# Row fills of stage three moved out of its norm, and unused identity products in the third and fourth norms

## The chip, the cores and the metric

The kernel runs on all 8 cores of one Trainium2 chip. Each core takes 2 of the 16 sequences (4 tiles of 128 tokens by 128 features) and works alone: no core waits for another. The time of a run is that of its slowest core, in microseconds (us).

## The reference, cut to what matters

A block of four stages, each with a norm ahead of it and a gated addition to x behind it:

```python
x = x + tanh(g_xattn[0]) * L0_xattn(layernorm(x), ctx, ...)   # 16 heads, 1601 keys
x = x + tanh(g_ffn[0])   * L0_ffn(layernorm(x), ...)          # 8 experts, the best 2
x = x + tanh(g_xattn[1]) * L1_xattn(layernorm(x), ctx, ...)   # 1 head, 1601 keys
x = x + tanh(g_ffn[1])   * L1_ffn(layernorm(x), ...)          # 2 transformer layers
```

The change lies in the norms of the third and the fourth stage and in the attention of the third:

```python
query = x @ Wq + bq;  key = ctx @ Wk + bk;  value = ctx @ Wv + bv
weights = softmax(query @ key.T / sqrt(128));  attended = weights @ value
```

## The kernel before, in words

Every stage is one block of instructions per engine, and the order inside a block is written out by hand with semaphores. A block ends with a barrier of all engines: no engine starts the next block before the last one has finished its own. The profile puts the wait for it down to the line of the `with` (L98, L111).

**Norms.** `layer_norm` (L104) is one such block, and the stages hang work of their own into it: `before` runs ahead on each engine, `beside` behind. VectorE takes the statistics of the four tiles (L131 to L143), GpSimd the power of -0.5 (L172), VectorE applies it (L151). In the third norm ("ln3") TensorE then turns the four normed tiles (L187) and ScalarE copies them out to `x_normed_T` (L200). In the fourth ("ln4") the normed tiles go back into x, and TensorE has nothing to do.

**The third stage.** Wk and Wq are folded into one weight, so that the scores are the folded queries against the context itself. Ahead of the norm TensorE turns the weights and the first 5 of 8 pieces of the context (L1306); behind it come the sixth piece, the folded queries (L1383) and the last pieces. ScalarE and VectorE split each piece into a high and a low part (L1318, L1323) and the queries too (L1403, L1395). GpSimd sets the bias row of the context's parts: ones in the high part of the first sequence ahead of the norm (L1359), and, after it has waited for `x_normed_T`, the other three rows of 1601 elements (L1374) and the ones row of the two `oT` tiles (L1376). TensorE waits for these ("cleared") at the head of `stage_three`'s own block. That block walks over 4 tiles of queries T: scores against 4 chunks of keys (3 products each, L1475 to L1477), the exponentials on ScalarE (L1523), the turning of the weights (L1468), the values (L1496) and the output (L1484, L1487). Tiles 0 and 1 belong to the first sequence, 2 and 3 to the second; `oT` is read first when T is 2.

**The fourth stage.** After the fourth norm's barrier GpSimd clears four parts of the arena (L1815) that ScalarE waits for; TensorE turns x (L1861), ScalarE and VectorE split it (L1952 to L2040), TensorE projects it (L1867 to L1869), ScalarE copies each projection out (L1987), and GpSimd and VectorE turn it by the rotary tables (L1825, L2048, L2049).

**Unused products.** `keep_warm` (L55) issues products of the 128x128 identity with itself into a PSUM bank that nobody reads. The kernel before calls it in the first norm (18 and 8 products), behind stage one (16) and in stage two (8).

Of the kernel before, what the change touches and what calls it, by code (L numbers as in the profile page):

```python
# [12 lines left out]
F32 = mybir.dt.float32  # L13
# [9 lines left out]
B = B_ALL // CORES  # L23
NT = B * S // P
TB = S // P
NK, DC = 1601, 96
# [74 lines left out]
        return self.ctx.enter_context(self.nc.Block())  # L101


def layer_norm(k, tag, in_place=False, before=None, beside=None):  # L104

    nc = k.nc  # L110
    with ExitStack() as ctx:  # L111

        s = Scope(nc, ctx, tag, cleared=tag == "ln2")
        stats = s.sb("stats", [P, NT, 6])
        names = ("mean", "half_sum", "spread", "square", "half_var", "var", "power", "rstd")
        mean, half_sum, spread, square, half_var, var, power, rstd = (s.sb(n, [P, NT]) for n in names)
        xn = k.x if in_place else s.sb("xn", [P, NT, D])
        G = 4
        turned = [s.ps(f"turned{i}", [P, BANK]) for i in range(min(2, NT // G))]
        step, var_done, root_done, power_set, xn_done, turned_full, turned_free, kept = (  # L120
            s.sem(n) for n in ("step", "var_done", "root_done", "power_set", "xn_done", "turned_full", "turned_free", "kept"))
        first = before(s) if before else {}
        more = beside(s, (turned_free, NT // G)) if beside else {}
        block = s.block()

        @block.vector
        def _(dve):
            if "vector" in first:
                first["vector"](dve)
            for t in range(NT):  # L130
                dve.bn_stats(stats[:, t, :], k.x[:, t, :]).then_inc(step, 1)  # L131

            dve.wait_ge(step, NT)
            me, ve, mo, vo = (stats[:, :, i] for i in (1, 2, 4, 5))
            dve.tensor_tensor(half_sum[:], me, mo, ALU.add).then_inc(step, 1)
            dve.tensor_tensor(spread[:], me, mo, ALU.subtract).then_inc(step, 1)
            dve.tensor_tensor(var[:], ve, vo, ALU.add).then_inc(step, 1)
            dve.wait_ge(step, NT + 3)
            dve.tensor_scalar(mean[:], half_sum[:], 0.5, None, ALU.mult).then_inc(step, 1)
            dve.tensor_scalar(half_var[:], var[:], 1.0 / D, LN_EPS, ALU.mult, ALU.add).then_inc(step, 1)  # L140
            dve.tensor_tensor(square[:], spread[:], spread[:], ALU.mult).then_inc(step, 1)
            dve.wait_ge(step, NT + 6)
            dve.scalar_tensor_tensor(out=var[:], in0=square[:], scalar=0.25, in1=half_var[:], op0=ALU.mult,  # L143
                                     op1=ALU.add).then_inc(var_done, 1)
            if "meanwhile" in more:
                more["meanwhile"](dve)
            dve.wait_ge(root_done, 1)
            if in_place:
                dve.wait_ge(kept, 1)
            for t in range(NT):  # L150
                ins = dve.tensor_scalar(xn[:, t, :], k.x[:, t, :], mean[:, t:t + 1], rstd[:, t:t + 1], ALU.subtract, ALU.mult)  # L151
                if t % G == G - 1:
                    ins.then_inc(xn_done, 1)
            if "vector" in more:
                more["vector"](dve)

        @block.sync
        def _(sp):
            if "sync" in first:
                first["sync"](sp)  # L160
            if "sync" in more:
                more["sync"](sp)

        @block.gpsimd
        def _(pool):
            if "gpsimd" in first:
                first["gpsimd"](pool)
            pool.memset(power[:], -0.5).then_inc(power_set, 1)  # L168

            pool.wait_ge(power_set, 1)  # L170
            pool.wait_ge(var_done, 1)
            pool.tensor_tensor(rstd[:], var[:], power[:], ALU.pow).then_inc(root_done, 1)  # L172
            if "gpsimd" in more:

                pool.wait_ge(root_done, 1)
                more["gpsimd"](pool)

        @block.tensor
        def _(pe):
            if "tensor" in first:  # L180
                first["tensor"](pe)
            for g in range(0 if in_place else NT // G):
                pe.wait_ge(xn_done, g + 1)
                if g >= 2:
                    pe.wait_ge(turned_free, g - 1)
                for j in range(G):
                    mm = pe.transpose(turned[g % 2][:, j * P:(j + 1) * P], xn[:, g * G + j, :], k.ident[:])  # L187
                mm.then_inc(turned_full, 1)
            if "tensor" in more:
                more["tensor"](pe)  # L190

        @block.scalar
        def _(act):
            if "scalar" in first:
                first["scalar"](act)
            if in_place:
                act.copy(k.xnT[:], k.x[:].rearrange("p t d -> p (t d)")).then_inc(kept, 1)
            for g in range(0 if in_place else NT // G):
                act.wait_ge(turned_full, g + 1)
                act.copy(k.xnT[:, g * BANK:(g + 1) * BANK], turned[g % 2][:]).then_inc(turned_free, 1)  # L200
            if "scalar" in more:
                more["scalar"](act)
# [1040 lines left out]
DA = DC + 1  # L1243


class FoldedAttention:
# [117 lines left out]
    def folded_queries(self, s, normed):  # L1364

        qk_ps = s.ps("qk_ps", [P, BANK])
        qk_full, qk_hi_done = s.sem("qk_full"), s.sem("qk_hi_done")
        FILLS, EARLY, AHEAD = len(self.FILLS), 2, 4
        between, after = range(self.TURN_BANKS, self.TURN_BANKS + EARLY), range(self.TURN_BANKS + EARLY, FILLS)

        def gpsimd(pool):
            pool.wait_ge(*normed)
            for part, one in ((self.ctxT[0][1], 0.0), (self.ctxT[1][0], 1.0), (self.ctxT[1][1], 0.0)):
                pool.memset(part[DC:DA, 0:NK].bitcast(F32), one)  # L1374
            for oT in self.oT:
                ins = pool.memset(oT[DC:DA, :], 1.0)  # L1376
            ins.then_inc(self.e["cleared"], 1)

        def tensor(pe):
            self.turn(pe, between[0])  # L1380
            pe.wait_ge(*normed)
            pe.wait_ge(self.folded_done, 1)
            pe.matmul(qk_ps[0:DA, :], self.folded[:], self.k.xnT[:], start=True, stop=True).then_inc(qk_full, 1)  # L1383
            for f in (*between[1:], *after):
                self.turn(pe, f)

        def meanwhile(dve):
            for f in range(EARLY):
                self.low(dve, f)

        def vector(dve):
            for f in range(EARLY, EARLY + AHEAD):
                self.low(dve, f)
            dve.wait_ge(qk_hi_done, 1)
            dve.scalar_tensor_tensor(out=self.qk[1][:], in0=qk_ps[0:DA, :], scalar=self.folded_bias[:, 0:1], in1=self.qk[0][:].bitcast(F32),  # L1395
                                     op0=ALU.add, op1=ALU.subtract)
            for f in range(EARLY + AHEAD, FILLS):
                self.low(dve, f)

        def scalar(act):  # L1400
            self.high(act, between[0])
            act.wait_ge(qk_full, 1)
            act.activation(self.qk[0][:], qk_ps[0:DA, :], ACT.Identity, bias=self.folded_bias[:, 0:1]).then_inc(qk_hi_done, 1)  # L1403
            for f in (*between[1:], *after):
                self.high(act, f)

        return {"gpsimd": gpsimd, "tensor": tensor, "scalar": scalar, "vector": vector, "meanwhile": meanwhile}


def stage_three(k, f):  # L1410
# [4 lines left out]
    with ExitStack() as ctx:  # L1415
        s = Scope(nc, ctx, "a3")
        f.make_room(s)
        oT = f.oT
        layer_norm(k, "ln3", before=f.first_columns, beside=f.folded_queries)
        probs = [s.sb(f"probs{i}", [P, NK]) for i in range(2)]  # L1420
        probsT = [s.sb(f"probsT{i}", [P, KT, P]) for i in range(2)]
# [12 lines left out]
        block = s.block()  # L1434
# [24 lines left out]
        def _(pe):  # L1459
# [36 lines left out]
                    mm = pe.matmul(o_ps[:, 0:DC], probsT[T % 2][0:m, t, :], f.ctx_rows[T // TB][0:m, t, :], start=(t == 0), stop=(t == KT - 1))  # L1496
                mm.then_inc(o_full, 1)

            pe.wait_ge(f.e["cleared"], 1)
            for T in range(NT + 2):  # L1500
                for c in range(KCH):
                    if 1 <= T <= NT:
                        turn_weights(T - 1, c)
                    if T < NT:
                        scores(T, c)
                    if T >= 2:
                        end(T - 2, c)
                if 1 <= T <= NT:
                    values(T - 1)

        @block.scalar
        def _(act):
# [695 lines left out]
```

## Time and profile before

| | |
|---|---|
| runs | 503.49, 506.55, 508.94 us; median 506.55 us |
| profiled execution | 504.41 us; its slowest core spans 502.6 us |
| cores | 494.6 to 502.6 us |
| busy on that core | PE 425.1 us (85%), DVE 323.9 (64%), ACT 276.6 (55%), POOL 139.2 (28%) |
| chain that ended last | PE 15%, DVE 6%, ACT 5%, POOL 3% of the span; the rest further back |

PE is TensorE, PEld its weight loads, DVE VectorE, ACT ScalarE, POOL GpSimd. The page and the views below are of the slowest core, core 4, unless another is named; times count from the start of that core's span. "PEclk" is the granted TensorE clock as a share of 2.4 GHz: 1.00 is the upper of its two levels, 0.50 the lower one, 1.2 GHz. The share of busy time is a mean over four stages with different limits, so the stretch around each edit is read by itself.

### The profile page before, as it was taken

The page shows a single profiled execution, that of the slowest core. Times are in us where ns is not written, and L with a number is a line of the kernel's source. Part 1 is how long each engine was busy: PE and PEld are TensorE (multiplying, and loading weights), DVE is VectorE, ACT ScalarE, POOL GpSimd, SP SyncE. Part 2 cuts the span into 40 slices and gives each one's busy share as a digit, 9 for nine tenths or more (in the row PEclk, how much of TensorE's full clock was granted, in tenths as well). Part 3 has the DMA queues.
Part 4 walks back from the last instruction along what each step waited for, and adds up shares of the span by engine and source line. Part 5 has one row for each costly group of instructions (what it writes and reads, how often), then busy time and mean ns, then how long its engine had stood idle before and what let it go on. Part 6 is the DMA issues. An engine that isn't in the chain of part 4 may idle for free. (4 is left out here: it accounts for less than half of the span.)

```text
span 502.6 us, 8831 instructions; the slowest of 8 cores (494.6 to 502.6 us)
## 1 busy us (share of the span) xinstructions
PE 425.1 (85%) x3259; PEld 296.7 (59%) x3259; DVE 323.9 (64%) x729; ACT 276.6 (55%) x532; POOL 139.2 (28%) x185
## 2 busy tenths in 40 slices
PE   7997999999899999888989858957469987377986
PEld 7336555555455543567878747945347776255875
DVE  5377588999699960175657464636966535995435
ACT  2462578778577879444434244425356645449543
POOL 4349626415302000050000050005752011781000
PEclk9795799999799999989999997985789999679999
DMA  6222525325213200085000000000000000000000
GB/s 96 82 53 54 90 63 112 68 73 126 55 22 67 90 26 1 1 207 162 26 1 2 0 2 0 2 1 1 0 0 1 2 1 1 0 0 1 2 2 21
DMA packets 20956, 19.02 MB, mean 38 GB/s; under 512 B 13199, under 2 KB 18376, under 8 KB 20914
## 3 DMA queue, kind: packets, MB, share of 16 engines
q1 hardware_dynamic: 17202, 12.06, 9.6%
q0 software_dynamic: 3712, 6.41, 6.3%
q8 instruction: 26, 0.43, 0.4%
q14 instruction: 16, 0.13, 0.1%
HBM read 11.84 MB, written 0.79 MB: 25 GB/s over the span
## 5 line engine op out<-in xcount | busy, mean ns | idle before, releaser
L915 DVE TENSOR_REDUCE a1m_maxima<-a1m_side 128x1 f32<-128x512 f32 (+1 forms) x208 | 126.3, 665 | 22.9 <-PE a1m_side L681 22.4
L857 ACT ACTIVATE a1m_probs<-a1m_score 128x1024 f32<-128x1024 f32 (+1 forms) x104 | 106.2, 1024 | 30.7 <-PE a1m_score L744 30.1
L681 PE MATMUL a1m_side<-a_k,a_q 64*128 64x512 f32 (+1 forms) x256 | 77.5, 432 | 2.7 <-DMA a_k<-a_k_lo 2.1
L744 PE MATMUL a1m_score<-a_q,a_k 64*128 64x256 f32 (+1 forms) x416 | 74.4, 313 | 0.0
L775 PE MATMUL a1m_o<-a1m_probs,a_v 128*9 128x256 f32 (+1 forms) x832 | 65.4, 386 | 2.8 <-ACT a1m_oT L864 1.3
L681 PEld LDWEIGHTS a1m_side<-a_k,a_q 64*128 64x128 f32 x256 | 39.7, 196 | 46.4 <-issue 23.8
L744 PEld LDWEIGHTS a1m_score<-a_q,a_k 64*128 64x128 f32 (+1 forms) x416 | 47.3, 185 | 7.9 <-issue 7.8
L2001 ACT ACTIVATE arena<-tr_score,tr_bias_s,tr_q_factor_s 128x128 f32<-128x128 f32 (+1 forms) x64 | 30.2, 509 | 2.8 <-DVE tr_bias_s L2077 2.7
L345 POOL DMA_DIRECT2D a_k<-a_k_hi x28 | 14.3, 519 | 61.0 <-ACT a1m_shift_rows L832 55.9
L1825 POOL TENSOR_TENSOR tr_part_a_s<-tr_qk_rows_s,t_rot_a 128x512 f32<-128x512 f32 x16 | 24.0, 1519 | 18.5 <-ACT tr_qk_rows_s L1987 15.5
L168 POOL MEMSET ln_power<- 128x4 f32 x4 | 0.4, 104 | 95.6 <-POOLq L98 95.5
L1188 ACT ACTIVATE m_silu<-ln_h 128x512 f32<-128x512 f32 (+1 forms) x24 | 14.4, 598 | 22.8 <-PE ln_h L1158 22.8
L775 PEld LDWEIGHTS a1m_o<-a1m_probs,a_v 128*9 128x9 f32 (+1 forms) x832 | 12.4, 88 | 20.6 <-ACT a1m_probs L857 5.7
L1911 PE MATMUL tr_work<-tr_v_s,tr_rotated_s 128*128 128x64 f32 x192 | 22.7, 275 | 1.5 <-ACT tr_rotated_s L1959 1.5
L1911 PEld LDWEIGHTS tr_work<-tr_v_s,tr_rotated_s 128*128 128x128 f32 x192 | 22.1, 192 | 2.4 <-issue 1.2
L1170 PE MATMUL ln_y<-m_w3T,m_hid 128*128 128x128 f32 (+1 forms) x192 | 22.6, 274 | 0.0
L1201 DVE TENSOR_TENSOR m_hid<-m_silu,ln_h 128x512 f32<-128x512 f32 (+1 forms) x24 | 16.4, 685 | 9.5 <-PE ln_h L1158 8.9
L1170 PEld LDWEIGHTS ln_y<-m_w3T,m_hid 128*128 128x128 f32 (+1 forms) x192 | 22.1, 191 | 0.2
L1877 PE MATMUL tr_work<-identity,tr_rotated_s 128*128 128x128 f32 x32 | 6.1, 325 | 18.1 <-DVE tr_rotated_s L2056 18.1
L1837 POOL TENSOR_TENSOR tr_rstd_s<-tr_var_s,t_minus_half 128x2 f32<-128x2 f32 x4 | 2.8, 696 | 65.8 <-DVE tr_var_s L2113 65.8
L2074 DVE TENSOR_REDUCE tr_neg_top_s<-tr_score 128x4 f32<-128x768 f32 (+1 forms) x12 | 12.5, 1044 | 9.6 <-PE tr_score L1893 9.6
L1208 DVE SCALAR_TENSOR_TENSOR x_tokens<-ln_y,m_gate,x_tokens 128x128 f32<-128x128 f32 x32 | 9.0, 343 | 14.9 <-PE ln_y L1170 14.9
(320 smaller groups left out, 930.5 us busy)
## 6 DMA issues: line engine op xcount, KB each, us to landing
arena<-in_L_ffn_W_dram POOLq DMA_DIRECT2D x16, 128.0 KB, 4.1
t_wqkv<-in_L_ffn_wqkv_dram SPq DMA_DIRECT2D x2, 768.0 KB
a_k<-a_k_hi SPq DMA_DIRECT2D x28, 50.0 KB
a_k<-a_k_hi POOLq DMA_DIRECT2D x28, 50.0 KB, 2.5
a_k<-a_k_lo POOLq DMA_DIRECT2D x28, 50.0 KB, 3.3
a_k<-a_k_lo SPq DMA_DIRECT2D x28, 50.0 KB
expert_w<-in_L_ffn_W_dram SPq DMA_DIRECT2D x1, 1364.0 KB, 7.8
a_ctx<-in_ctx_dram SPq DMA_DIRECT2D x2, 576.0 KB
```

Source lines behind the costliest of these rows:

```text
L345: eng.dma_start(self.k4[slot][HALF * i + at:HALF * i + at + HD1, pair, :].bitcast(F32), src[row:row + HD1, :].bitcast(F32)).then_inc(self. ...
L681: mm = pe.matmul(side[bank][:, j * width:(j + 1) * width], q4[b][rows, h0 // 2 + p, qt * P:(qt + 1) * P], k4[n % SLOTS][rows, p, at:at + w ...
L744: return pe.matmul(score_ps[step % 2][0:n, cols], k4[g % SLOTS][rows, p, t * P:t * P + n], q4[b][rows, h0 // 2 + p, :], start=True, stop=True)
L775: mm = pe.matmul(o_ps[QUAD * j:QUAD * j + HD1 + 1, 0:S], v9[b][0:n, t, h0 + j, :], probs[step % NPB][0:n, at:at + S], start=(t == 0), stop ...
L857: act.activation(probs[step % NPB][0:n, :], score_ps[step % 2][0:n, :], ACT.Exp, scale=float(HD1) ** -0.5).then_inc(probs_done, 1)
L915: dve.tensor_reduce(to, from_, X, ALU.max).then_inc(max_done, 1)
L1170: mm = pe.matmul(y[e % 2][:, t * D:(t + 1) * D], hid[e % 2][0:h, c, t * P:(t + 1) * P], self.w3T[0:h, e, c, :], start=(c == 0), stop=(c == ...
L1188: act.activation(silu[u % 2][0:h, :], h1[u % 2][0:h, :], ACT.Silu).then_inc(self.silu_done, 1)
L1201: dve.tensor_tensor(hid[e % 2][0:h, c, :], silu[u % 2][0:h, :], h2[u % 2][0:h, :], ALU.mult).then_inc(self.hid_done, 1)
L1825: pool.tensor_tensor(by_head(q.part_a[j % 2]), by_head(q.qk_rows[j]), w.rot_a[l][:, t, part, :].unsqueeze(1).broadcast_to([P, H4, HD4]), A ...
L1911: mm = pe.matmul(to[:, h * HD4:(h + 1) * HD4], q.pT[f % 2][:, i * (j + 1) + kt, :], q.v[:, kt, h * HD4:(h + 1) * HD4], start=(kt == 0), st ...
L2001: ins = act.activation(q.probs[j][:, to:to + keys], q.score[:, at:at + keys], ACT.Exp, bias=q.bias[j][:, i:i + 1], scale=q.q_factor[:, t, ...
```

## The change

Three rows of fills leave the gpsimd program of the third norm for a new gpsimd program in `stage_three`'s block, behind the barrier; "cleared" then counts the two rows of the second sequence, and TensorE waits for them when T reaches 2. `layer_norm` gets a call of `keep_warm` on TensorE, between what a stage hangs in ahead and the wait for the normed tiles: 12 products in the third norm, 38 in the fourth, none in the others.

```diff
+WARM_IN_NORM = {"ln3": 12, "ln4": 38}
...
             if "tensor" in first:
                 first["tensor"](pe)
+            k.keep_warm(pe, turned[0], WARM_IN_NORM.get(tag, 0))
             for g in range(0 if in_place else NT // G):
                 pe.wait_ge(xn_done, g + 1)
...
         def gpsimd(pool):
             pool.wait_ge(*normed)
-            for part, one in ((self.ctxT[0][1], 0.0), (self.ctxT[1][0], 1.0), (self.ctxT[1][1], 0.0)):
-                pool.memset(part[DC:DA, 0:NK].bitcast(F32), one)
-            for oT in self.oT:
-                ins = pool.memset(oT[DC:DA, :], 1.0)
-            ins.then_inc(self.e["cleared"], 1)
+            pool.memset(self.ctxT[0][1][DC:DA, 0:NK].bitcast(F32), 0.0)
...
-            pe.wait_ge(f.e["cleared"], 1)
             for T in range(NT + 2):
+                if T == TB:
+                    pe.wait_ge(f.e["cleared"], B)
...
+        @block.gpsimd
+        def _(pool):
+            for oT in f.oT:
+                pool.memset(oT[DC:DA, :], 1.0)
+            for part, one in zip(f.ctxT[1], (1.0, 0.0)):
+                pool.memset(part[DC:DA, 0:NK].bitcast(F32), one).then_inc(f.e["cleared"], 1)
```

## Rows read from the trace of the kernel before

**Rows 1.** The cores: span and mean granted TensorE clock of each.

```profile
core 0: 501.9 us, clock 0.925
core 4: 502.6 us, clock 0.922
core 6: 502.4 us, clock 0.922
```

**Rows 2.** Timeline, POOL and DVE, end of norm three: start, us, engine, line, instruction [idle].

```profile
298.07 1.43 POOL L1374 MEMSET a_ctxT_lo<- 1x1601 f32 x1
299.44 0.35 POOL L1376 MEMSET a_oT<- 1x128 f32 x2
...
297.77 0.81 DVE L1323 TENSOR_TENSOR a_ctxT_lo<-ln_turn,a_ctxT_hi 96x512 fp32r<-96x512 f32 x2
```

**Rows 3.** Timeline of PE, norm three and the first scores behind it.

```profile
290.85 1.55 PE L1306 MATMUL ln_turn<-identity,f_ctx 128*96 128x128 f32 x13
293.92 0.66 PE L187 MATMUL ln_turned<-identity,ln_xn 128*128 128x128 f32 x4 [1.51 <-DVE ln_xn L151]
...
300.14 0.47 PE L1475 MATMUL a_score<-a_ctxT_hi,a_qk_lo 97*128 97x512 f32 x1 [3.29 <-PEq L111]
```

**Rows 4.** Timeline of PE, the first call of keep_warm in norm one (18 products).

```profile
1.53 5.91 PE L58 MATMUL ln_early<-identity 128*128 128x128 f32 x36 [1.53 <-POOL identity L373]
```

**Rows 5.** Stretches of keep_warm's line alone: stretch, length, busy PE, PEld, PEclk, DMA.

```profile
1.40:4.90 3.50, 3.37 (x16) 3.37 (x17) 1.00 0.72 168
```

**Rows 6.** Timeline by engine, norm four and the start of stage four.

```profile
336.48 0.87 DVE L131 BATCH_NORM_STATS2 ln_stats<-x_tokens 128x6 f32<-128x128 f32 x4 [1.24 <-PEq L98]
339.44 1.11 DVE L151 TENSOR_SCALAR x_tokens<-x_tokens,ln_mean,ln_rstd 128x128 f32<-128x128 f32 x4 [1.20 <-POOL ln_rstd L172]
341.03 1.08 PE L1861 MATMUL tr_work<-identity,x_tokens 128*128 128x128 f32 x4 [6.18 <-PEq L111]
342.08 0.37 ACT L1952 CAST t_hT_hi<-tr_work 64x256 fp32r<-64x256 f32 x1 [5.00 <-POOL arena L1815]
343.87 0.80 PE L1867 MATMUL tr_work<-t_wqkv_hi,t_hT_lo 128*128 128x512 f32 x1 [1.75 <-DVE t_hT_lo L2040]
345.56 0.59 ACT L1987 COPY tr_qk_rows_s<-tr_work 128x512 f32<-128x512 f32 x1 [1.97 <-PE tr_work L1869]
346.29 7.41 POOL L1825 TENSOR_TENSOR tr_part_a_s<-tr_qk_rows_s,t_rot_a 128x512 f32<-128x512 f32 x5 [4.39 <-ACT tr_qk_rows_s L1987]
350.11 0.40 PE L1867 MATMUL tr_work<-t_wqkv_hi,t_hT_lo 128*128 128x512 f32 x1
350.34 0.40 PE L1868 MATMUL tr_work<-t_wqkv_lo,t_hT_hi 128*128 128x512 f32 x1
```

**Rows 7.** Stretches of core 4: length, busy (instructions) of each engine, PEclk, DMA.

```profile
300.10:302.00 1.90, 1.86 (x8) 1.59 (x9) 0.89 (x2) 0.00 (x0) 0.00 (x0) 0.98 0.04 9
302.00:308.70 6.70, 5.27 (x19) 4.36 (x19) 2.86 (x6) 3.00 (x9) 0.00 (x0) 0.50 0.00 0
336.40:341.00 4.60, 0.00 (x0) 0.00 (x1) 2.77 (x15) 0.62 (x1) 1.29 (x3) 0.50 0.01 2
346.20:349.70 3.50, 3.50 (x10) 2.76 (x9) 3.50 (x5) 3.34 (x6) 3.41 (x3) 0.50 0.00 0
```

**Rows 8.** The same view of core 6: norm three, then the start of stage three's block.

```profile
289.20:291.20 2.00, 2.00 (x11) 1.53 (x9) 1.91 (x6) 1.31 (x4) 1.13 (x2) 0.50 0.02 4
291.20:291.80 0.60, 0.01 (x1) 0.00 (x0) 0.60 (x4) 0.55 (x1) 0.00 (x0) 0.50 0.00 0
291.80:296.00 4.20, 4.19 (x13) 2.66 (x14) 1.98 (x4) 1.53 (x4) 2.32 (x2) 0.50 0.00 0
299.40:309.60 10.20, 8.76 (x30) 7.18 (x29) 4.84 (x9) 3.00 (x9) 0.00 (x0) 0.50 0.01 2
```

**Rows 9.** The same view of core 7, from its first scores in stage three's block.

```profile
292.90:294.70 1.80, 1.80 (x8) 1.50 (x9) 0.89 (x2) 0.00 (x0) 0.00 (x0) 1.00 0.03 9
294.90:301.50 6.60, 5.16 (x19) 4.25 (x18) 2.66 (x6) 3.00 (x9) 0.00 (x0) 0.50 0.00 0
```

## The prediction

> **What bounds the kernel now.** I read the cores first [rows 1]: cores 4, 6 and 0 end within 0.7 us of each other, so a loss on any of the three shows in the time, and a gain must reach all three. Then, on core 4, the timelines around the edits. In norm three [rows 2], POOL fills rows until 299.79 (299.44 + 0.35), VectorE is done at 298.58 (297.77 + 0.81), and TensorE starts its scores at 300.14 [rows 3], 0.35 after POOL: POOL ends that norm, with VectorE 1.21 us behind it. In norm four [rows 6] TensorE waits 6.18 us; VectorE begins at 336.48 and ends at 340.55 (339.44 + 1.11), and TensorE follows at 341.03, 0.48 later. So the room for unused work is 1.51 us in norm three, the idle time ahead of the turning of the normed tiles [rows 3], and some 4.1 us in norm four. Last, the stretches [rows 7]: the granted clock falls to its lower level at about 302, although the scores have begun, and is low again through norm four up to 349.7.
>
> **The price of one product.** Norm one shows it [rows 4]: 18 calls leave 36 records, so each call is two passes. 16 of them take 3.37 us [rows 5], 0.211 each; the other 20 take (5.91 - 3.37 - 0.27 for the drain of the last)/20 = 0.113. The clock column prints 1.00 over both; I go by the pace, since 0.21 to 0.27 is also what one of the four records of L1861 takes at a granted 0.50 [rows 6, 7]. A product costs 0.226 us at the upper level and 0.422 at the lower.
>
> **Norm three.** The three rows and two tiles that leave ln3 take the POOL end off the path: -1.21. The one row left starts with `x_normed_T` as before and ends some 3 us ahead of VectorE. The fills in the new block (two of 0.18 and two of 1.43, 3.2 us from its start) are waited for at T = 2. A tile T is about a quarter of 336 - 300 us, so T = 2 comes over 10 us later: nothing is late, and nothing else is queued on POOL there. Of VectorE's early work beside them, the maxima read PSUM. I take 0 for the fills, bounds 0 and +0.4 (a fill of 1.43 us held against one small operation).
>
> The 12 products stand behind the 13 records that begin at 290.85; the next slot is at 290.85 + 13 x 0.113 = 292.3. 24 records x 0.113 = 2.71 end at 295.0, where the turning stood ready at 293.92: +1.1. Queued behind it are the copy, the folded queries (L1383), their split and VectorE's last two pieces, so VectorE ends at 299.7 instead of 298.58, and the scores start 0.1 earlier than before, not 1.2. The products spend what POOL gives back.
>
> On core 6 the clock falls before they start [rows 8], and its idle time is only 0.60 us. 24 records cost between 2.7 and 24 x 0.211 = 5.1. The products are dense there, so I expect the clock back within the norm, after some 7 of them at the lower level: 7 x 0.211 + 17 x 0.113 = 3.4, or +2.8. Of the 4.20 us at 0.50 that follow, about 1.4 come back at the upper level, and POOL's lead there was 0.3: the scores start about 1.1 later.
>
> **Does the clock then hold in stage three?** On core 7 the scores had run 1.95 us at full rate before the clock fell all the same [rows 9]; on core 4 1.8. After the change core 4 has 1.9 to 2.0 when its clock would fall: I take no gain there, and keep the bounds: nothing, or half of the 5.27 us of TensorE work in that dip [rows 7], -2.6. On core 6 half of 8.76 [rows 8], -4.4. A later start could also lengthen a dip, by up to 0.8 there.
>
> **Norm four.** The 38 products are 76 records from about 336.4, with the clock already low [rows 7]. As in norm one I take 16 at the lower level: 16 x 0.211 + 60 x 0.113 = 10.15 us; bounds 76 x 0.113 = 8.6 and 76 x 0.211 = 16.0. They end at 336.4 - 0.1 + 10.15 + 0.17 (drain) = 346.6; with the barrier's 0.48, L1861 starts at 347.1 instead of 341.03: +6.1. Everything in stage four stands behind that barrier. What comes back is the warm clock. The turning of x gains nothing, because ScalarE waits for POOL's clearing of the arena [rows 6], which moves with the barrier. The first projection takes 1.69 us from 343.87 to ScalarE's copy at 345.56; at the upper level its three products stand 0.23 apart (350.11, 350.34) and the last takes 0.40, so 2 x 0.23 + 0.40 + 0.05 = 0.91: -0.8. From then on POOL runs five rotary products back to back for 7.41 us [rows 6], so a faster TensorE returns no more.
>
> **The sum.** -0.1 + 6.1 - 0.8 = +5.2 on core 4; on core 6 the later start adds up to 1 more, or its dip goes. The profiled execution, 504.41 us, is 1.8 above its span and 2.1 below the median of the three runs; I add the sum to the median: 506.55 + 5.2 = 511.8. A change of 1%, 5.1 us, is what a measurement of this kernel can tell from none, and the forecast, slower, stands at that bound.
>
> The Trainium skill (TensorE: Matmul & The Clock Gate, Back-to-back issue gap) puts a sustained pair of weight load and product with 128 columns at about 81 ns. By it 38 products would be an estimated 3.1 us, inside the 4.1 us of room, and the sum would turn negative. Norm one speaks against that [rows 4]: 18 such calls took 5.91 us, at least 226 ns each. The rival that goes this way is the second below, worked out from rows.
>
> **Rivals.**
> 1. Not slower: the clock holds through stage three on all of cores 0, 4 and 6, because TensorE is busy where it idled in norm three. For it: on core 6 products replace idle time and slow work. Against: the idle time of some 3 us between the last work of norm three and the scores stays, and core 7 [rows 9]. It decides if the clock is still at 1.00 when the first weights are turned. Core 4: +5.2 - 2.6 = +2.6; core 6: +6.3 - 4.4 = +1.9; the slowest gives some 509. Chance 0.27.
> 2. Faster: a product costs one record. Then 12 x 0.113 = 1.36 fits into 1.51, 38 x 0.113 = 4.3 into about 4.1, POOL's 1.21 and the projection's 0.8 are kept, a dip perhaps too: -2.0 to -4.6, or 502 to 504.6. That the unused products are dropped ahead of the chip would come to about the same (-1.2). Against both: [rows 4], where products that nobody reads ran, two records each. Chance 0.06.
> 3. Slower still: the clock comes back late in norm four. With 32 records at the lower level, 32 x 0.211 + 44 x 0.113 = 11.7, 1.6 more; and with core 6's later start and a dip that stays, 514 to 515. Chance 0.13.
>
> **How the numbers follow.** My forecast has 0.54: +3.8 to +6.8, the lower end with a clock that comes back early in norm four (8.6 instead of 10.15), the upper with core 6 as slowest. About 0.31 of it lies over 5.1. Slower by over 1%: 0.31 + 0.13 = 0.44. Within 1%: 0.23 + 0.27 = 0.50. Faster: 0.06. The range 507.5 to 515.0 takes in the forecast, the first rival and most of the third; it leaves out the second and the far ends.
>
> **What would show it.** In the profile after: 24 records of L58 ahead of L187 and 76 in norm four; L187's start some 1.1 us later against the norm's start, and VectorE, not POOL, last before the barrier; the fills beside the first scores with nobody waiting; L1861 some 10.5 us behind L131 instead of 4.55; the first projection at 0.23 per product. I am wrong if a call leaves one record, if L1861 does not move, or if stage three's dip is gone on the slowest cores.

## The result and the profile after

The changed kernel took 518.16 us, median of 4 runs (515.94 to 527.06), beside 505.02 us for the kernel before: a ratio of 1.0231 [1.0161, 1.0300]. Two repeats put it lower, 1.0115 [1.0035, 1.0195] and 1.0101 [1.0041, 1.0161]. The ratios and the pool leave out runs in which one die was slower as a whole and runs over 1.5% above the fastest of their kernel; figures over the cores of all runs leave out the first kind alone. Pooled, 12 runs of the changed kernel have a mean of 512.8 us, and the 48 of the kernel before in the later measurements 506.4: it is slower by 6.4 us, 1.3%. The mean core, over 18 runs of the changed kernel and 80 of the kernel before, went from 500.0 to 505.0 us.

The cores of the profiled run, 515.94 us:

```profile
core 0: 498.9 us, clock 0.956
core 1: 508.4 us, clock 0.943
core 2: 506.3 us, clock 0.943
core 3: 499.9 us, clock 0.956
core 4: 502.7 us, clock 0.946
core 5: 505.6 us, clock 0.949
core 6: 507.2 us, clock 0.933
core 7: 514.2 us, clock 0.920
```

Core 7 is 5.8 us behind the next, where three had stood within 0.7 us of each other [rows 1]. So there are two questions: what the edits did on every core, and what core 7 did besides. First the edits, in the timeline of core 4 (start, us, engine, line, instruction, idle time ahead); behind the edits the line numbers are 3 to 8 higher than before:

```profile
286.07 2.84 PE L58 MATMUL ln_turned<-identity 128*128 128x128 f32 x24
288.75 0.60 PE L191 MATMUL ln_turned<-identity,ln_xn 128*128 128x128 f32 x4
290.10 1.43 POOL L1377 MEMSET a_ctxT_lo<- 1x1601 f32 x1 [3.57 <-ACT x_normed_T L204]
292.55 0.81 DVE L1327 TENSOR_TENSOR a_ctxT_lo<-ln_turn,a_ctxT_hi 96x512 fp32r<-96x512 f32 x2
293.63 0.35 POOL L1515 MEMSET a_oT<- 1x128 f32 x2 [2.11 <-POOLq L114]
293.68 0.47 PE L1475 MATMUL a_score<-a_ctxT_hi,a_qk_lo 97*128 97x512 f32 x1 [2.06 <-PEq L114]
...
329.36 10.35 PE L58 MATMUL ln_turned<-identity 128*128 128x128 f32 x76 [1.64 <-PEq L98]
329.36 0.87 DVE L134 BATCH_NORM_STATS2 ln_stats<-x_tokens 128x6 f32<-128x128 f32 x4 [1.25 <-PEq L98]
340.16 0.63 PE L1869 MATMUL tr_work<-identity,x_tokens 128*128 128x128 f32 x4 [0.45 <-PEq L114]
343.00 0.50 PE L1875 MATMUL tr_work<-t_wqkv_hi,t_hT_lo 128*128 128x512 f32 x1 [2.21 <-DVE t_hT_lo L2048]
344.18 0.58 ACT L1995 COPY tr_qk_rows_s<-tr_work 128x512 f32<-128x512 f32 x1 [1.46 <-PE tr_work L1877]
```

24 and 76 records: two per product. In norm three POOL's single row ends at 291.53 and VectorE at 293.36, so VectorE is now last before the barrier, and the normed tiles no longer wait for VectorE but stand behind the products, where they had waited 1.51 us [rows 3]. In norm four the products outlast VectorE by far: the turning of x begins 10.80 us behind the first statistics, where it was 4.55 [rows 6]. The stretches of core 4 (length, busy time and count of PE, PEld, DVE, ACT, POOL, then PEclk and DMA) show the granted clock (a dip, below, is a stretch at its lower level):

```profile
294.50:299.60 5.10, 3.44 (x21) 2.92 (x20) 3.36 (x7) 2.41 (x8) 2.24 (x2) 0.97 0.00 0
299.60:303.00 3.40, 3.40 (x14) 2.75 (x12) 1.75 (x3) 0.58 (x1) 0.00 (x0) 0.55 0.00 0
303.00:305.00 2.00, 2.00 (x20) 2.00 (x19) 1.21 (x5) 1.06 (x4) 0.00 (x0) 1.00 0.00 0
...
330.00:333.00 3.00, 3.00 (x17) 3.00 (x16) 1.69 (x12) 0.00 (x0) 1.02 (x1) 0.50 0.01 3
333.00:338.00 5.00, 5.00 (x45) 5.00 (x45) 0.44 (x2) 0.00 (x0) 0.00 (x0) 0.96 0.00 0
338.00:341.00 3.00, 2.34 (x20) 1.94 (x18) 0.00 (x0) 0.00 (x0) 1.03 (x4) 1.00 0.00 0
```

The scores and the first weights run at the upper level, and the stretch at 0.55 that follows is 3.4 us long; before, the clock fell during the scores and stayed low for 6.7 us [rows 7]. In norm four it comes back to the upper level at about 333, and the other products run at full pace.

The same cuts on all eight cores, in us: each number is the time between the first instructions of two places, averaged over the cores of a profile (over three profiles for the kernels before and after). "Scores" is from the first turning of weights in norm three to the first scores, "block" from there to norm four's statistics, "turning" from there to the turning of x, "rotary" from there to POOL's first rotary product, "rest" from there to the end; "the four" is the sum of the four before it.

| kernel | scores | block | turning | rotary | the four | rest |
|---|---|---|---|---|---|---|
| before | 10.77 | 37.19 | 4.55 | 5.26 | 57.8 | 156.50 |
| after | 10.71 | 35.28 | 10.81 | 5.03 | 61.8 | 157.06 |
| fills_only | 10.02 | 36.88 | 4.55 | 5.26 | 56.7 | 158.16 |
| norm3_fills | 10.86 | 35.11 | 4.55 | 5.26 | 55.8 | 157.25 |
| norm4_only | 10.72 | 37.70 | 11.26 | 4.77 | 64.4 | 157.76 |
| one_pass | 9.42 | 36.32 | 6.37 | 4.62 | 56.7 | 159.21 |
| bridge | 10.43 | 35.30 | 4.56 | 5.25 | 55.5 | 156.32 |
| six_and_seven | 9.45 | 34.29 | 4.55 | 5.26 | 53.6 | 157.13 |
| fitted | 9.76 | 34.89 | 4.65 | 5.14 | 54.4 | 156.39 |
| six_and_seven_again | 9.60 | 36.68 | 6.23 | 4.66 | 57.2 | 157.67 |

The touched stretches lose 4.0 us: nothing in norm three, a gain of 1.9 in stage three's block, a loss of 6.3 in norm four, and 0.2 back at the first projection. The block takes 34.1 us where no dip touches it: on 11 of 24 cores after, on none before, where it takes 35.7 to 39.0.

Core 7 is another matter. Its touched stretches take 60.9 us, below the mean, and its loss lies mostly in the first stage, whose code is unchanged: it reaches norm two after 218.3 us, core 0 after 205.3. Two of its stretches there:

```profile
core 7: us, PE busy (x) PEld busy (x) DVE busy (x) ACT busy (x) POOL busy (x), PEclk, DMA share, GB/s
39.80:73.90 34.10, 31.02 (x118) 18.53 (x116) 19.56 (x29) 11.96 (x20) 21.60 (x26) 0.50 0.34 70
74.00:100.00 26.00, 25.82 (x288) 14.44 (x288) 22.42 (x45) 20.04 (x23) 8.31 (x13) 1.00 0.29 67
```

Core 4 of the kernel before has the same dip, half as long:

```profile
39.10:56.20 17.10, 14.54 (x59) 10.43 (x59) 11.67 (x18) 4.25 (x9) 15.37 (x17) 0.50 0.23 49
```

### The profile page after: what moved, and what is told of

It is laid out like the page before. It is cut to its first block and busy times, and to the rows that moved or that the text cites. A ratio compares the mean times of both kernels' runs of the same rounds, so it can differ in the third digit from the quotient of the medians.

```text
span 514.2 us, 9031 instructions; the slowest of 8 cores (498.9 to 514.2 us)
## 1 busy us (share of the span) xinstructions
PE 441.2 (86%) x3359; PEld 310.0 (60%) x3359; DVE 324.6 (63%) x729; ACT 277.3 (54%) x532; POOL 139.2 (27%) x185
## 5 line engine op out<-in xcount | busy, mean ns | idle before, releaser
L685 PE MATMUL a1m_side<-a_k,a_q 64*128 64x512 f32 (+1 forms) x256 | 78.7, 442 | 1.7 <-DMA a_k<-a_k_lo 1.6
L1205 DVE TENSOR_TENSOR m_hid<-m_silu,ln_h 128x512 f32<-128x512 f32 (+1 forms) x24 | 16.4, 684 | 11.4 <-PE ln_h L1162 10.8
```

The source lines that it names most:

```text
L685: mm = pe.matmul(side[bank][:, j * width:(j + 1) * width], q4[b][rows, h0 // 2 + p, qt * P:(qt + 1) * P], k4[n % SLOTS][rows, p, at:at + w ...
L1205: dve.tensor_tensor(hid[e % 2][0:h, c, :], silu[u % 2][0:h, :], h2[u % 2][0:h, :], ALU.mult).then_inc(self.hid_done, 1)
```

## The experiments

Three accounts were to be told apart: that the edits act each in its own stretch, with the sizes of the table (A); that the change slows stage one too, as core 7 suggested (B); and that both sets of products lose time and their losses add (C).

**again_before, again_after: both kernels as they are, a second time.**

> The kernel before once more. Theory A (the two edits act only from the third norm to the first rotary products of stage four, some 4.5 us on the mean of the cores; what the slowest core lost beyond that is chance in stage one, whose clock differs from run to run): the time from the start to the second norm again spreads over the cores, and in some runs a core of this kernel too needs 215 us or more for it; ratio 1.00. Theory B (the added instructions also slow stages one and two, whose code is the same): this kernel stays at 203 to 214 us there on all cores, as in its first profile.

> The changed kernel once more. Theory A: the stretch from norm three to the first rotary product is again 60 to 66 us (57.7 before on the mean of the cores), stage one lies within the spread of the kernel before, the mean over the cores' spans is 4 to 5 us above the kernel before and the ratio of the slowest core 1.008 to 1.013. Theory B: stage one is again longer by 3 us or more on the mean of the cores, and the ratio 1.02 or more.

The kernel before against itself gave 1.0049 [0.9986, 1.0112], the kernel after 1.0115 [1.0035, 1.0195]. Its stretches repeat: 10.65, 35.18, 10.67 and 5.08 us, as A had it. No core was as late in stage one as core 7 had been (214.0 at most), and the time fell with it. About half of the first measurement's 2.3% did not come back. But in the profile of the kernel before no core needed 215 us for the way to norm two either (213.7 at most): the late core that A expected of it was not seen there.

**fills_only: the move of the fills without any product.**

```diff
-WARM_IN_NORM = {"ln3": 12, "ln4": 38}
+WARM_IN_NORM = {}
```

> Only the fills are moved; no product is added. Both theories: TensorE starts its scores at VectorE's end, 1.2 us earlier on cores whose clock is up in norm three and 0.3 where it is down. Theory A: the stretch from norm three to the first rotary product falls from 57.7 to 55.5 to 57.4 on the mean of the cores, ratio 0.994 to 1.000. A rival on the clock: an earlier start keeps the clock up through stage three's first tile, and up to 2.6 us more come back. Theory B says nothing here but for stage one: equal to the kernel before.

1.0004 [0.9945, 1.0063]. Where the clock is up in norm three, the scores start 9.29 us behind its beginning instead of 10.52, which is the 1.2 us that POOL had held. It doesn't reach the end, because the dip of stage three stays. Timeline of core 7:

```profile
285.71 0.66 PE L191 MATMUL ln_turned<-identity,ln_xn 128*128 128x128 f32 x4 [1.50 <-DVE ln_xn L154]
290.70 0.47 PE L1475 MATMUL a_score<-a_ctxT_hi,a_qk_lo 97*128 97x512 f32 x1 [2.06 <-PEq L114]
291.56 0.63 PE L1475 MATMUL a_score<-a_ctxT_hi,a_qk_lo 97*128 97x512 f32 x1
296.24 1.12 PE L1468 MATMUL a_turn<-identity,a_probs 128*128 128x128 f32 x4 [1.44 <-ACT a_probs L1531]
```

A good mark of the clock is the time from the first scores (L1475) to the first weights (L1468). It is 4.2 us where the clock stays up over it, and longer where it falls meanwhile: 296.24 - 290.70 = 5.54 here, with 0.63 us instead of 0.39 from the second product on. It is long on 6 of 8 cores of this kernel, on 23 of 24 in the three profiles of the kernel before, and on 6 of 24 after.

**norm3_fills: the fills and the 12 products, nothing in norm four.**

```diff
-WARM_IN_NORM = {"ln3": 12, "ln4": 38}
+WARM_IN_NORM = {"ln3": 12}
```

> The changed kernel without the products of the fourth norm. Theory A: norm three to the scores 10.3 where the clock is up and 11.9 where it is down, as in the changed kernel; stage three's block 34.1 to 37.9, 35.3 on the mean (37.2 before); fourth norm 4.55. Norm three to the first rotary product 55.8 on the mean of the cores, 2.0 less than before; ratio 0.993 to 0.999. Rival C: 1.003 or more.

0.9966 [0.9921, 1.0011]: not slower, which C needed. On cores with the clock up the scores start after 10.24 us, the gain of the fills spent, and the block shrinks as in the changed kernel. Its mark is long on one core of eight. The block takes 34.1 us on four cores and 35.7 on three, where the clock dips behind the first weights. Timeline of core 1, and that core's whole block:

```profile
288.21 2.84 PE L58 MATMUL ln_turned<-identity 128*128 128x128 f32 x24
290.89 0.60 PE L191 MATMUL ln_turned<-identity,ln_xn 128*128 128x128 f32 x4
295.82 0.47 PE L1475 MATMUL a_score<-a_ctxT_hi,a_qk_lo 97*128 97x512 f32 x1 [2.06 <-PEq L114]
334.50 1.08 PE L1869 MATMUL tr_work<-identity,x_tokens 128*128 128x128 f32 x4 [6.18 <-PEq L114]
```

```profile
295.90:330.00 34.10, 29.67 (x216) 26.38 (x216) 17.80 (x45) 13.87 (x45) 3.07 (x5) 0.99 0.00 1
```

**norm4_only: the kernel before with the 38 products in norm four.**

```diff
+            k.keep_warm(pe, turned[0], {"ln4": 38}.get(tag, 0))
             for g in range(0 if in_place else NT // G):
```

> The kernel before with the 38 products of the fourth norm alone; fills and third norm as before. Theory A: all of the loss is here. From the fourth norm's first statistics to the first turning of x 10.5 to 12.1 us instead of 4.55, 0 to 0.7 back until the first rotary product; norm three and stage three as before (10.8 and 37.2 on the mean of the cores); the mean over the cores' spans +5.5 to +6.5, ratio 1.010 to 1.016. Rival C (the products of norm three and the fills cost time as well, and the two norms' losses add): this kernel loses clearly less than the changed one, ratio under 1.008.

Its four runs took 509.84 to 532.97 us and give no ratio. The stretch is clear all the same: 11.26 us instead of 4.55, 10.69 to 12.09 by core. C, by which this kernel would lose clearly less than the changed one, does not hold: its four stretches take 64.4 us, those of the changed kernel 61.8. Core 4, where the clock came back late:

```profile
330.74 0.87 DVE L131 BATCH_NORM_STATS2 ln_stats<-x_tokens 128x6 f32<-128x128 f32 x4 [1.24 <-PEq L98]
330.74 11.60 PE L58 MATMUL ln_turned<-identity 128*128 128x128 f32 x76 [1.63 <-PEq L98]
342.78 0.63 PE L1862 MATMUL tr_work<-identity,x_tokens 128*128 128x128 f32 x4 [0.45 <-PEq L111]
```

The block stays long (37.70), so the gain there belongs to norm three's edits.

**one_pass: each product as a transpose of the identity, one record instead of two.**

```diff
-            k.keep_warm(pe, turned[0], WARM_IN_NORM.get(tag, 0))
+            for i in range(WARM_IN_NORM.get(tag, 0)):
+                pe.transpose(turned[0][:, 0:P], k.ident[:], k.ident[:])
```

> As the changed kernel, but each unused product is a transpose of the identity, which leaves one record instead of two; all else is the same. Theory A: 12 records x 0.113 = 1.36 us fit into the 1.5 us of room in norm three, so the scores start 1.0 to 1.2 us earlier than before; 38 records in norm four, 16 of them at the lower clock, take 5.9 us for 4.1 of room, so the first turning of x comes 1 to 2 us later and the first projection gives 0.8 back. The stretch from norm three to the first rotary product is 55 to 58 us, ratio 0.99 to 1.00. Theory B (added instructions slow the early stages): stage one as long as in the changed kernel, ratio above 1.01.

1.0259 [1.0117, 1.0401], where A had 0.99 to 1.00; but it comes from a single run, whose core 1 was in stage one until 219.96 us. The ratio settles nothing, the stretches do. Core 4:

```profile
284.35 1.47 PE L186 MATMUL ln_turned<-identity 128*128 128x128 f32 x12
286.02 0.66 PE L192 MATMUL ln_turned<-identity,ln_xn 128*128 128x128 f32 x4 [0.20 <-DVE ln_xn L154]
328.92 6.01 PE L186 MATMUL ln_turned<-identity 128*128 128x128 f32 x38 [1.64 <-PEq L98]
335.38 0.63 PE L1870 MATMUL tr_work<-identity,x_tokens 128*128 128x128 f32 x4 [0.45 <-PEq L114]
```

With half the records norm three has room for them (the normed tiles wait again, 0.20 us), and norm four loses 1.8 us instead of 6.3. The price is per record. But with half the records ahead of the scores the mark is long on 5 of 8 cores.

**after_third: the changed kernel again, with more runs.**

> The changed kernel a third time, for the spread of its runs: the first measurement gave a ratio of 1.023, the second 1.0115, with intervals that overlap. Theory A: from norm three to the first rotary product 61 to 63 us again, the mean over cores and runs some 5 to 6 us above the kernel before beside it, ratio 1.008 to 1.015, stage one's mean within 2 us of the kernel before. Theory B (stages one and two are slowed too): ratio 1.018 or more, stage one's mean 3 us or more above.

1.0101 [1.0041, 1.0161]; stretches 10.60, 35.27, 10.71 and 5.07 us. Core 2 was in stage one until 217.95 us.

**bridge: fills_only, with 7 products behind the folded queries, into the bank of the turned weights.**

```diff
-        weights_ps = s.ps("weights", [P, BANK])
+        weights_ps = self.weights_ps = s.ps("weights", [P, BANK])
...
+            self.k.keep_warm(pe, self.weights_ps, 7)
```

> The fills are moved, no product stands ahead of the norm's wait or in the fourth norm; 7 products (14 records, 1.6 us) stand at the end of the third norm's TensorE program instead, in the idle time between its last turning and the barrier. If it is that idle time ahead of the scores that loses the clock in stage three, its block takes 34.1 us on all cores (37.2 before, 36.9 with the fills alone), norm three to the scores 9.3 to 11, and the whole stretch to the first rotary product 53.5 to 55; ratio 0.990 to 0.997. If what was done ahead of the turning decides, as the 12 products would have it, stage three's block stays at 36 to 38 on at least half of the cores, and the stretch at 56 to 57.

0.9981 [0.9912, 1.0050]. The mark is short on all 8 cores. On cores 0 and 6, with the clock up, the 14 records cost nothing (scores after 9.29 us, block 34.1, first rotary product after 53.2); on the six others they run at the lower level and hold the barrier, scores after 10.8, and a dip behind the first weights leaves the block at 35.7. Neither of the two expectations is met: seven products in the idle time ahead of the scores are enough for the mark, but not for the whole block. Core 4 and core 6:

```profile
290.48 2.58 PE L58 MATMUL ln_weights<-identity 128*128 128x128 f32 x14
...
291.06 1.78 PE L58 MATMUL ln_weights<-identity 128*128 128x128 f32 x14
```

**six_and_seven: bridge, with 6 products in norm three, so that the clock is up for the seven.**

```diff
-WARM_IN_NORM = {}
+WARM_IN_NORM = {"ln3": 6}
```

> Fills moved; 6 products ahead of the third norm's wait (12 records, 1.36 us for 1.5 of room where the clock is up), 7 at the end of the norm's TensorE program, none in the fourth norm. If both idle times of that norm count for the clock, stage three's block takes 34.1 us on most cores and norm three to the scores 9.3 to 10.8: 53.2 to 55 us to the first rotary product (57.8 before, 55.5 with the 7 alone), ratio 0.988 to 0.997. If the 7 alone do what can be done, 55 to 56 as with them.

0.9967 [0.9914, 1.0019]. Six products fit into the idle time: the normed tiles still wait 0.16 us. Seven of 8 cores run norm three in 9.29 us and the block in 34.1, with the clock at 1.00 throughout, and reach the first rotary product after 53.2 us. Core 4:

```profile
288.83 1.50 PE L58 MATMUL ln_turned<-identity 128*128 128x128 f32 x12
290.50 0.66 PE L191 MATMUL ln_turned<-identity,ln_xn 128*128 128x128 f32 x4 [0.16 <-DVE ln_xn L154]
293.26 1.78 PE L58 MATMUL ln_weights<-identity 128*128 128x128 f32 x14
```

```profile
294.70:328.80 34.10, 30.07 (x220) 26.64 (x218) 18.18 (x46) 13.83 (x44) 3.10 (x4) 1.00 0.00 1
```

The six runs that count have a mean of 503.7 us, the lowest of all, but beside the kernel before the interval holds no change.

**fitted: 6 products in norm three, 4 behind the queries, 10 in norm four.**

```diff
-WARM_IN_NORM = {"ln3": 6}
+WARM_IN_NORM = {"ln3": 6, "ln4": 10}
...
-            self.k.keep_warm(pe, self.weights_ps, 7)
+            self.k.keep_warm(pe, self.weights_ps, 4)
```

> Fills moved; 6 products ahead of the third norm's wait, 4 at its end, 10 in the fourth norm. 10 products are 20 records: 16 at 0.213 and 4 at 0.112 make 3.9 us for some 4.1 of room, so the first turning of x comes 4.55 to 4.8 us behind the first statistics (10.7 with 38 products, 6.4 with 38 records of one pass). If the clock then stays up to the first projection, 0.7 us come back there (4.58 instead of 5.26); if it has fallen again by then, nothing. Norm three to the first rotary product 52.6 to 55.5 us, ratio 0.987 to 0.997.

0.9996 [0.9904, 1.0087]. Ten products in norm four nearly fit: L1870 comes after 4.55 to 5.15 us by core, and 0.1 us is lost and 0.1 returned on the mean core. They buy nothing, and this interval does not show the gain of 0.3 to 1.3% that was expected.

**before_look: the kernel before, one profile.**

> The kernel before, one more profile, for stage one alone. Theory A: its time to the second norm lies between 203 and 220 us on the eight cores, with the mean within 2 us of 208.7, and with enough cores one above 214 shows. Theory B: none above 214, in three profiles of this kernel, where the changed ones show 7 of 72.

507.98 us; stretches 10.71, 37.26, 4.55 and 5.26. No core came to norm two after 211.9 us, as B had it. But the long dip is there: 27.3 us on core 3. The other line is the latest core of after_third, core 2, with the same length of dip and the same 86 products in it:

```profile
43.00:70.30 27.30, 24.14 (x86) 13.19 (x86) 14.56 (x22) 10.28 (x17) 13.94 (x22) 0.50 0.33 70
...
43.70:71.00 27.30, 24.05 (x86) 13.18 (x86) 14.55 (x22) 10.26 (x17) 14.02 (x22) 0.50 0.37 70
```

**six_and_seven_again: not the kernel that its expectation names.** It was meant as a repeat of six_and_seven. The kernel that ran has 6 products in norm three and 17 in norm four, and none behind the queries:

```diff
-WARM_IN_NORM = {"ln3": 12, "ln4": 38}
+WARM_IN_NORM = {"ln3": 6, "ln4": 17}
```

> Six products in norm three and seven behind its queries, a second time. If the stretch from norm three to the first rotary product is what counts, it is 53.2 us on most cores (57.8 before) and 56.0 where the clock is down ahead of the six; the mean core then ends some 4 us earlier and the slowest core 2 to 4 us earlier, a ratio of 0.992 to 0.997. If stage one's spread hides it, the same stretches are seen and the ratio is 0.997 to 1.003. If extra products anywhere slow stage one, some core passes norm two later than 214 us, which none of 24 cores of the kernel before did in three profiles.

1.0017 [0.9971, 1.0064]. So the expectation was not tested, and six_and_seven stands on one profile and six runs. What ran tells something else. Six products without the seven do not hold the clock: the mark is long on 6 of 8 cores, and the block is back at 36.7 us. Two stretches of core 2, from its first scores on:

```profile
297.00:299.00 2.00, 2.00 (x6) 1.60 (x6) 0.69 (x1) 0.00 (x0) 2.00 (x4) 0.59 0.00 0
299.00:305.00 6.00, 4.56 (x16) 3.64 (x16) 2.42 (x6) 2.42 (x8) 0.90 (x1) 0.50 0.00 0
```

And 34 records in norm four move L1869 by 1.7 us (6.23 instead of 4.55) and return 0.7 at the projection, where the clock stays up on seven cores.

## Why the prediction was right and wrong

It said 511.8 us, slower, at the bound of what can be told; the measurement said 518.16, outside the range.

- **The price of a product, two records**: right. 24 and 76 records, and one_pass halves the cost. The page of the Trainium skill that was weighed there (TensorE: Matmul & The Clock Gate, Back-to-back issue gap) gives about 81 ns for a pair with 128 columns; the 24 records of core 4 take (2.84 - 0.27)/23 = 0.112 us each, so the measurement decides against it. The second rival, which went that way, is out.
- **Norm three**: right. Turning +1.0 us with the clock up (5.31 behind norm three's start instead of 4.30), scores 0.3 earlier (10.24 instead of 10.52; forecast 0.1); with the clock down +2.65, forecast +2.8, and scores 11.9 instead of 11.0 to 11.3. The fills cost nothing, and alone they give the 1.2 us.
- **"I take no gain there"**, stage three's clock: wrong, by 1.9 us. The step that failed is the reason against the first rival, that "the idle time of some 3 us between the last work of norm three and the scores stays". The prediction's own terms, a turning 1.1 later and scores 0.1 earlier, cut it by 1.2: it is 2.06 us now. That alone does not do it (fills_only has the same 2.06 us, and its mark stays long on 6 of 8 cores), nor do six products, or 12 transposes, with it; the 12 products with the fills do (the mark is long on only 6 of 24 cores, and on 1 of 8 in norm3_fills). The point from which that rival was to decide, the first weights at the upper level, is met on 20 of 24 cores (0.66 us for four; 1.11 on 22 of 24 before). As that rival stood, the clock up through the block on all of cores 0, 4 and 6, it did not come: in the first profile their blocks take 34.1, 35.7 and 37.9 us. Core 7, the slowest, has no dip there (34.1), which the prediction had named as a sign of being wrong. The 12 products without the move of the fills were not run, so how much of it is the fills' stays open.
- **Norm four, +6.1**: right, +6.26 (the stretch takes 10.54 to 12.08 by core). The cores near 12 are those of the third rival; two of eight in the first profile.
- **Warm clock at the first projection, -0.8**: mostly wrong, -0.24. Where the clock is still up the stretch falls from 5.26 to 4.58, 0.7 us, but that is so on 2 of 24 cores, those that waited some 12 us; on 13 it is down again when the projection comes, and the stretch is 5.26 as before; on the other 9 it falls during the projection (4.68 to 4.89).
- **Nothing later**: wrong by 0.6 us. The rest grows from 156.5 to 157.1, by a further stretch at the lower level on some cores: the same 9, with 157.8 to 160.5, while the other 15 have 156.1 to 156.5.
- **The sum**, +5.2 on core 4: the two misses nearly cancel, and the stretches give -0.1 - 1.9 + 6.3 - 0.2 + 0.6 = +4.7 on the mean core. The sum was near, two of its steps were not.
- **"I add the sum to the median of the three runs"**: this is the step that put the time outside the range. It takes the rest of the slowest core as fixed. The slowest cores of the two profiles, core 7 after and core 4 before, are 11.5 us apart, and of these only 4.3 are the touched stretches (60.9 and 56.7 us): 4.9 are the way to norm two (218.3 and 213.4), 2.2 the way from there to norm three (78.4 and 76.2), both in unchanged code, and 0.1 the rest. Over 24 cores of each kernel, the way to norm two, in unchanged code, takes 203 to 214 us before and 203 to 218 after, and the slowest core of eight sets the time. The first measurement had drawn such a core; the repeats, 510.79 and 515.70 us, lie at the range's middle and just above its end. So that the first measurement fell outside the range is in part bad luck, but the range had no term for it.

Does the change itself make stage one slower (B)? The means do not show it: 208.4 and 208.9 us, a difference of 0.5 with a 95% interval of 2.0 either side. In the profiles, 6 of 64 cores of kernels with products added reach norm two later than any core before (213.7 us), without them none of 32; with the profiles of norm4_only and six_and_seven_again it is 9 of 80. The spans of all runs, which take in every stage, are a larger sample, and late cores are as common before: 32 of 640 cores lie over 10 us above the kernel's median core, 7 of 144 after; over 12 us it is 16 and 6. In one run of the kernel before, core 1 took 518.8 us and the other seven 495.3 to 502.6. So a late core needs no change to the kernel; that the change makes the latest ones a little more frequent is not excluded, and no run tested it by itself.

No version beats the kernel before by more than its measurement is uncertain. six_and_seven is the best, with 4.2 us less in the four stretches in its one profile; its ratio does not show a gain.

## What to carry over

Unused products must fit the idle time of the place where they stand, counted in records at the lower clock: 38 products in a room of 4 us cost 6.3 us on the mean core, 10 cost 0.1. When work moves, recompute the idle time on both sides of it and the work ahead of the next stage, not only who ends last: here the 12 products, with the fills moved, changed the next stage's clock. And when eight cores share the time, a forecast needs the spread of the unchanged stages of the slowest core in its range, even when every stretch of the change is priced well.

## What the runs showed of the hardware

The granted clock's dip in stage one, in unchanged code, lasted 17 us on one core and 34 on another. In the first profile core 7 was at the lower level for 44 us in all on its way to norm two, core 0 for 10, and core 7 got there 13.0 us later, 2.5% of its span.

Transposes alone bring the clock back: in one_pass, core 4, the 38 transposes of norm four begin at 328.92, and TensorE has no other work until they end at 334.93; the clock is low for the first half of them and up for the rest:

```profile
328.90:332.30 3.40, 3.38 (x17) 3.40 (x18) 2.07 (x13) 0.62 (x1) 1.11 (x2) 0.52 0.01 2
332.30:335.00 2.70, 2.63 (x23) 2.39 (x21) 0.70 (x3) 0.00 (x0) 0.00 (x0) 0.97 0.00 0
```

In two profiles a third value of the clock stood in the rows for long stretches: in fills_only on cores 0 and 1 but not on 2 and 3 of the same die, in one_pass on cores 4 and 5 but not on 6 and 7. Core 1 of fills_only, then its core 2:

```profile
460.00:470.00 10.00, 9.86 (x72) 8.28 (x70) 5.16 (x9) 6.85 (x24) 0.00 (x0) 0.81 0.01 2
...
460.00:470.00 10.00, 9.38 (x84) 8.78 (x81) 4.31 (x9) 5.05 (x18) 0.00 (x0) 1.00 0.00 1
```

72 records against 84 in 10 us: the rest of stage four took 164.9 us on core 1 and 156.2 on core 2, and 163.5 and 166.8 on the two cores of one_pass, which lengthens the rest of both kernels in the table. fills_only has no added product, so the products aren't needed for it. The Trainium skill (TensorE: Matmul & The Clock Gate, Seeing it yourself) tells of a limiter that takes a whole die to 13/16 of the clock. The value of 0.81 agrees with that; the two cores of the same die that kept 1.00 do not.
